# Axial attention with relative positions: earlier strings, a band matmul for sums of relative vectors, and one block for qkv

**Trace summary.** The page is one execution under the profiler, slowest core; times in us unless marked ns, Lnnn a source line. Parts: engine busy times, 40 slices in busy tenths (PEclk is TensorE's granted clock), DMA queues, the critical chain, the costliest instruction groups (busy, mean ns, idle before and its releaser), DMA issues. The chain is left out here.

```text
span 4408.1 us, 87610 instructions
## 1 busy us (share of the span) xinstructions
PE 3289.6 (75%) x37253; PEld 2391.6 (54%) x37253; DVE 2627.3 (60%) x3451; ACT 2171.5 (49%) x3130; POOL 252.6 (6%) x457
## 2 busy tenths in 40 slices
PE   1188884402578987898789878987898789878986
PEld 0055553001235776567666756675667566756675
DVE  5989895575975554456455545554555455545554
ACT  1145454001004666566556655665566556655665
POOL 0000000001011100110011001100110011001100
PEclk7588886756789999999899989998999899989998
DMA  4000001052003311321132114211321132113211
GB/s 118 0 2 2 2 2 41 11 123 60 0 12 94 75 46 31 86 64 46 38 98 65 48 32 100 65 49 36 77 73 46 31 77 73 46 31 96 72 46 39
DMA packets 154671, 226.45 MB, mean 51 GB/s; under 512 B 124268, under 2 KB 128752, under 8 KB 137808
## 3 DMA queue, kind: packets, MB, share of 16 engines
q1 hardware_dynamic: 140816, 185.09, 16.6%
q0 software_dynamic: 13440, 35.40, 3.5%
HBM read 158.12 MB, written 24.83 MB: 42 GB/s over the span
## 5 line engine op out<-in xcount | busy, mean ns | idle before, releaser
L493 PE MATMUL a_lg_ps<-a_rmat,a_strings 96*128 96x512 f32 x256 | 166.4, 799 | 63.8 <-ACT a_strings L425 45.1
L450 ACT COPY a_pt<-a_turn_ps 128x512 f32<-128x512 f32 x128 | 69.2, 587 | 188.2 <-PE a_turn_ps L504 188.2
L1659 DVE TENSOR_TENSOR e3s_wta<-e3s_hats 128x640 f32<-128x640 f32 x204 | 153.9, 820 | 8.4 <-PE e3s_turn_ps L1460 8.4
L1659 DVE TENSOR_TENSOR e5s_wta<-e5s_hats 128x640 f32<-128x640 f32 x204 | 153.7, 821 | 8.3 <-PE e5s_turn_ps L1460 8.3
L1659 DVE TENSOR_TENSOR e6s_wta<-e6s_hats 128x640 f32<-128x640 f32 x204 | 153.8, 820 | 8.0 <-PE e6s_turn_ps L1460 8.0
L1564 ACT COPY e6s_wsel<-e6s_turn_ps 120x1024 f32<-120x1024 f32 x136 | 136.3, 1021 | 44.2 <-PE e6s_turn_ps L1460 44.1
L1659 DVE TENSOR_TENSOR e4s_wta<-e4s_hats 128x640 f32<-128x640 f32 x204 | 154.0, 821 | 6.2 <-PE e4s_turn_ps L1460 6.2
L1564 ACT COPY e3s_wsel<-e3s_turn_ps 120x1024 f32<-120x1024 f32 x136 | 136.0, 1020 | 43.7 <-PE e3s_turn_ps L1460 43.6
L1564 ACT COPY e2s_wsel<-e2s_turn_ps 120x1024 f32<-120x1024 f32 x136 | 136.2, 1021 | 43.3 <-PE e2s_turn_ps L1460 43.3
L1564 ACT COPY e1s_wsel<-e1s_turn_ps 120x1024 f32<-120x1024 f32 x136 | 135.9, 1020 | 43.8 <-PE e1s_turn_ps L1460 43.7
L1564 ACT COPY e4s_wsel<-e4s_turn_ps 120x1024 f32<-120x1024 f32 x136 | 136.1, 1021 | 43.3 <-PE e4s_turn_ps L1460 43.0
(11 more groups left out here) (650 smaller groups left out, 7978.4 us busy)
## 6 DMA issues: line engine op xcount, KB each, us to landing
b_wb<-pixel_weights_scratch SPq DMA_DIRECT2D x36, 512.0 KB, 19.8
e0s_win<-windows_scratch SPq DMA_DIRECT2D x51, 320.0 KB
e4s_win<-windows_scratch SPq DMA_DIRECT2D x51, 320.0 KB
e1s_win<-windows_scratch SPq DMA_DIRECT2D x51, 320.0 KB
e2s_win<-windows_scratch SPq DMA_DIRECT2D x51, 320.0 KB
e5s_win<-windows_scratch SPq DMA_DIRECT2D x51, 320.0 KB
e6s_win<-windows_scratch SPq DMA_DIRECT2D x51, 320.0 KB
e3s_win<-windows_scratch SPq DMA_DIRECT2D x51, 320.0 KB
```

Source lines behind the costliest of these rows:

```text
L450: act.copy(pt[:, 4 * k:4 * k + 4, :], turn_ps[:, k % 2, :].rearrange("p (m n) -> p m n", n=P)).then_inc(turned_copied, 1)
L493: pe.matmul(lg_ps[:, e % 2, :], strings[0:96, e * P:(e + 1) * P], rmat[0:96, e * CH:(e + 1) * CH], start=True, stop=True).then_inc(lg_read ...
L1659: step = dve.tensor_tensor(view(to, a * 40, [[WIN, m], [Q, WR], [1, Q]]), view(hat, 0, [[HATS, m], [1, WR], [0, Q]]), view(hat, WR + Q * a ...
```

**Old kernel.**

- time, median of 3 runs: 4410.71 us (4402.01 to 4411.08)
- profiled execution: time, span: 4410.28 us, 4408.1 us
- mean granted TensorE clock: 0.874
- TensorE matmul busy: 3289.6 us (75%)
- VectorE busy: 2627.3 us (60%)
- ScalarE busy: 2171.5 us (49%)
- start of the qkv matmuls (L182): 26.03 us
- first VectorE work on relative vectors (L304): 71.81 us
- first VectorE work of tile 0 (L558): 173.53 us
- last row maximum, before the tail of the tiles (L572): 666.63 us

**Computes.**

```python
def _bn(x, gamma, beta, axes):
    m = jnp.mean(x, axes, keepdims=True)
    v = jnp.var(x, axes, keepdims=True)
    return (x - m) * jax.lax.rsqrt(v + EPS) * gamma.reshape(shp) + beta.reshape(shp)

N, C, H, W = x.shape                      # x here is the group norm of the input, one group per channel
gp = C // G                               # G = 8 groups
xh = jnp.transpose(x, (0, 3, 1, 2)).reshape(N * W, C, H)
qkv = _bn(jnp.einsum('bci,oc->boi', xh, w_qkv), g_qkv, b_qkv, (0, 2)).reshape(N * W, G, 2 * gp, H)
q, k, v = qkv[:, :, :gp // 2], qkv[:, :, gp // 2:gp], qkv[:, :, gp:]
emb = relative[:, (ki - qi + K - 1).reshape(-1)].reshape(2 * gp, K, K)
q_emb, k_emb, v_emb = emb[:gp // 2], emb[gp // 2:gp], emb[gp:]
qr = jnp.einsum('bgci,cij->bgij', q, q_emb) * 0.1
kr = jnp.swapaxes(jnp.einsum('bgci,cij->bgij', k, k_emb), 2, 3) * 0.1
qk = jnp.einsum('bgci,bgcj->bgij', q, k)
stacked = _bn(jnp.concatenate([qk, qr, kr], axis=1), g_sim, b_sim, (0, 2, 3))
sim = jax.nn.softmax(stacked.reshape(N * W, 3, G, H, H).sum(axis=1), axis=-1)
sv = jnp.einsum('bgij,bgcj->bgci', sim, v)
sve = jnp.einsum('bgij,cij->bgci', sim, v_emb) * 0.1
out = _bn(jnp.concatenate([sv, sve], axis=1).reshape(N * W, 2 * C, H), g_out, b_out, (0, 2))
out = out.reshape(N, W, C, 2, H).sum(axis=3)
```

**Change tried.** The instance norm ahead of qkv moves into the qkv block and is applied in two halves. Statistics of qkv are read from the PSUM banks, each before ScalarE copies the bank out. For the relative vectors, a 127 x 4 transposed copy is loaded; its terms are spread over 128 columns and multiplied by a 127 x 64 band of ones on TensorE, in place of ten reductions over 64 x 64 windows on VectorE. In the tiles, strings of tile t+2 are turned into `lg_ps` after the values of tile t were weighed, and ScalarE copies them out then; before, strings of tile t+1 were turned into `back_ps` at the start of iteration t, right ahead of the logits of that tile.

```diff
@@ attention_qkv
-    instance_norm(nc, st, x[:, :], gx[:, :])
+    gstats, gmv, rstd = st.sb("gstats", [P, NCH, 6]), st.sb("gmv", [P, 2]), st.sb("grstd", [P, 1])
...
             pe.wait_ge(loads, 16 * 9)
             for k in range(2 * NCH):
                 hf, c = divmod(k, NCH)
+                if k < NCH:
+                    pe.wait_ge(normed, c // 4 + 1)
                 if k >= 4:
                     pe.wait_ge(done, k - 3)
+                    pe.wait_ge(taken, k - 3)
...
         @block.scalar
         def _(act):
+            act.wait_ge(gready, 1)
+            act.activation(rstd[:, :], rstd[:, :], ACT.Sqrt).then_inc(groot, 1)
             for k in range(2 * NCH):
                 act.wait_ge(mm, k + 1)
+                act.wait_ge(taken, k + 1)
...
         @block.vector
         def _(dve):
+            for c in range(NCH):
+                last = dve.bn_stats(gstats[:, c, :], x[:, c * CH:(c + 1) * CH])
+            link(dve, last)
+            link(dve, dve.bn_aggr(gmv[:, :], gstats[:, :, :]))
+            dve.tensor_scalar(rstd[:, :], gmv[:, 1:2], EPS, None, ALU.add).then_inc(gready, 1)
+            dve.wait_ge(groot, 1)
+            link(dve, dve.reciprocal(rstd[:, :], rstd[:, :]))
+            for c in range(2):
+                part = slice(c * HW // 2, (c + 1) * HW // 2)
+                dve.tensor_scalar(gx[:, part], x[:, part], gmv[:, 0:1], rstd[:, 0:1], ALU.subtract, ALU.mult).then_inc(normed, 1)
+            for k in range(2 * NCH):
+                hf, c = divmod(k, NCH)
+                dve.wait_ge(mm, k + 1)
+                dve.bn_stats(stats[:, hf, c, :], banks[:, k % 4, :]).then_inc(taken, 1)
+            dve.wait_ge(taken, 2 * NCH)
+            dve.wait_ge(done, 2 * NCH)
             for hf in range(2):
-                dve.wait_ge(done, NCH * (hf + 1))
-                flat = qkv[:, hf, :, :].rearrange("p w h -> p (w h)")
-                for c in range(NCH):
-                    link(dve, dve.bn_stats(stats[:, hf, c, :], flat[:, c * CH:(c + 1) * CH]))
                 link(dve, dve.bn_aggr(mv[:, hf, :], stats[:, hf, :, :]))
@@ attention_scales_and_core: sums of the relative vectors
-            sp.dma_start(rel[:, :, :].rearrange("p a b -> p (a b)"),
-                         for_rows(ins["relative"].rearrange("(z a) b -> z (a b)", z=1), P)).then_inc(rel_loaded, 16)
+            sp.dma_start(relt[:, :], ins["relative_t"]).then_inc(rel_loaded, 16)
+            sp.dma_start(band[:, :], ins["band"]).then_inc(rel_loaded, 16)
...
-            dve.wait_ge(rel_loaded, 16)
-            for side in range(2):
-                for k, (a, b) in enumerate(((0, 0), (0, 1), (1, 1))):
-                    link(dve, dve.tensor_tensor(relsq[:, side * 3 + k, :], rel[:, side * 2 + a, :], rel[:, side * 2 + b, :], ALU.mult))
-                for c in range(2):
-                    link(dve, dve.tensor_reduce(rows[:, side * 5 + c, :], rel_ij(relf, side * 2 + c), AX.X, ALU.add))
-                for k in range(3):
-                    link(dve, dve.tensor_reduce(rows[:, side * 5 + 2 + k, :],
-                                                rel_ij(relsq[:, :, :].rearrange("p a b -> p (a b)"), side * 3 + k), AX.X, ALU.add))
+            dve.wait_ge(rel_loaded, 32)
+            link(dve, dve.tensor_copy(view(terms[:, :], 0, [[5, 2], [1, 2]]), view(relt[:, :], 0, [[2, 2], [1, 2]])))
+            for k, (a, b) in enumerate(((0, 0), (0, 1), (1, 1))):
+                link(dve, dve.tensor_tensor(view(terms[:, :], 2 + k, [[5, 2]]), view(relt[:, :], a, [[2, 2]]), view(relt[:, :], b, [[2, 2]]), ALU.mult))
+            dve.tensor_copy(spread[:, :, :], view(terms[:, :], 0, [[1, 10], [0, P]])).then_inc(widened, 1)
+            for half_rows in range(2):
+                dve.wait_ge(summed, half_rows + 1)
+                link(dve, dve.tensor_copy(rows[:, 5 * half_rows:5 * half_rows + 5, :],
+                                          turn_ps[:, half_rows, 0:5 * H].rearrange("p (k h) -> p k h", h=H)))
             dve.wait_ge(tiles_loaded, 16 * 2 * TILES)
...
+            pe.wait_ge(rel_loaded, 32)
+            pe.wait_ge(widened, 1)
+            for k in range(10):
+                step = pe.matmul(turn_ps[:, k // 5, k % 5 * H:(k % 5 + 1) * H], spread[:, k, :], band[:, :], start=True, stop=True)
+                if k % 5 == 4:
+                    step.then_inc(summed, 1)
@@ attention_scales_and_core: the tiles
             def keep_strings(t):
                 act.wait_ge(strung, t + 1)
                 act.wait_ge(lg_ready, 8 * t)
-                act.copy(strings[0:96, :], back_ps[0:96, :, :].rearrange("p a f -> p (a f)")).then_inc(strung_copied, 1)
+                act.copy(strings[0:96, :], lg_ps[0:96, :, :].rearrange("p a f -> p (a f)")).then_inc(strung_copied, 1)
...
             string(1)
+            keep_strings(1)
             exponent(0)
             for t in range(TILES):
-                if t + 1 < TILES:
-                    keep_strings(t + 1)
...
                 act.wait_ge(sv_done, t + 1)
                 act.copy(sv_sb[:, :], turn_ps[:, 0, 0:64 * CG]).then_inc(sv_copied, 1)
+                if t + 2 < TILES:
+                    keep_strings(t + 2)
                 act.wait_ge(back, 2 * t + 1)
...
             def turn_strings(t):
                 pe.wait_ge(scaled, 4 * (t + 1))
                 if t:
-                    pe.wait_ge(kept, 2 * (t - 1))
+                    pe.wait_ge(lg_used, 8 * t)
                 for e, first in enumerate(STRINGS):
-                    step = pe.transpose(back_ps[0:96, e // 4, e % 4 * P:(e % 4 + 1) * P], row[:, first:first + 96], ident[:, :])
+                    step = pe.transpose(lg_ps[0:96, e // 4, e % 4 * P:(e % 4 + 1) * P], row[:, first:first + 96], ident[:, :])
...
             def turn_back(t):
                 pe.wait_ge(rel_copied, t + 1)
-                if t + 1 < TILES:
-                    pe.wait_ge(strung_copied, t + 2)
+                if t:
+                    pe.wait_ge(kept, 2 * t)
...
             make_logits(0)
+            turn_strings(1)
             for t in range(TILES):
                 if t + 1 < TILES:
-                    turn_strings(t + 1)
                     make_logits(t + 1)
                 turn_probs(t)
                 relate(t)
                 weigh_values(t)
+                if t + 2 < TILES:
+                    turn_strings(t + 2)
                 turn_back(t)
```

More of the change, by code:

```diff
@@ L134, in attention @@
             qt = st.sb("qt", [P, TILES, 8, H])
-            rel = st.sb("rel", [P, 8, 2 * H - 1])
-            attention_scales_and_core(nc, st, x, qt, rel, o_sb, rs, ins, scratch)
+            attention_scales_and_core(nc, st, x, qt, o_sb, rs, ins, scratch)
         with ExitStack() as ctx:
@@ L144, in attention_qkv @@
     gx = st.sb("gx", [P, HW])
-    instance_norm(nc, st, x[:, :], gx[:, :])
+    gstats, gmv, rstd = st.sb("gstats", [P, NCH, 6]), st.sb("gmv", [P, 2]), st.sb("grstd", [P, 1])
+    gready, groot, normed = st.sem("gready"), st.sem("groot"), st.sem("normed")
     wq, qkv = st.sb("wq", [P, 2, P]), st.sb("qkv", [P, 2, W, H])
@@ L152, in attention_qkv @@
     prep, avgd, root, rooted, stored = (st.sem(n) for n in ("prep", "avgd", "root", "rooted", "stored"))
-    affine = st.sem("affine")
+    affine, taken = st.sem("affine"), st.sem("taken")
     link = Link(st.sem("link"))
@@ L226, in bn_finish, with attention_scales_and_core @@
     link(dve, dve.tensor_copy(mo[:, 0:1], mo[:, 3:4]))
-def attention_scales_and_core(nc, st, x, qt, rel, o_sb, rs, ins, scratch):
+def attention_scales_and_core(nc, st, x, qt, o_sb, rs, ins, scratch):
     R = 2 * H - 1
[L231 to L239, removed]
     sums = st.sb("sums", [P, 2, 5, TILES])
@@ L253, in attention_scales_and_core @@
     early = f0[:, :, :].rearrange("p a b -> p (a b)")
-    relsq = early[:, 0:6 * R].rearrange("p (k r) -> p k r", k=6)
-    rows = early[:, 6 * R:6 * R + 10 * H].rearrange("p (k h) -> p k h", k=10)
+    rows = early[:, 0:10 * H].rearrange("p (k h) -> p k h", k=10)
+    spread = early[0:R, 10 * H:10 * H + 10 * P].rearrange("p (k r) -> p k r", k=10)
+    relt, band, terms = st.sb("relt", [R, 4]), st.sb("band", [R, H]), st.sb("terms", [R, 10])
+    widened, summed = st.sem("widened"), st.sem("summed")
     mx = st.sb("mx", [P, H])
@@ L2045, in layout @@
         "g_sim": a["L0_conv_g_sim"], "b_sim": a["L0_conv_b_sim"],
-        "g_out": a["L0_conv_g_out"], "b_out": a["L0_conv_b_out"], "relative": a["L0_conv_relative"],
+        "g_out": a["L0_conv_g_out"], "b_out": a["L0_conv_b_out"], "relative_t": rel[0:4].T,
+        "band": ((np.arange(2 * H - 1)[:, None] >= i) & (np.arange(2 * H - 1)[:, None] <= i + H - 1)).astype(np.float32),
         "rel_v": vemb, "rel_qk": relqk.reshape(96, -1),
```

**Effect.** Faster: a run takes 0.58% less time than it did.

The changed kernel takes 4382.64 us (4382.04 to 4384.43, 4 runs) against 4410.9 us in the same comparison: 28.3 us less, ratio 0.9942 with a 95% interval of 0.9924 to 0.9959. Forecast were 4374 us (4357 to 4391).

The account below looks back on a forecast made before the run. VectorE was taken to bound the preparation and the 16 attention tiles, chaining its passes and waiting for TensorE between logit-bank reads. 4410.7 - 13 - 24, with 0 for the strings, gave 4373.7, predicted as 4374 us, range 4357 to 4391.

Parts of the forecast that it names:

- One block for qkv: Preparation: qkv matmuls begin 8.5 us earlier, statistics run beside the evictions, saving some 5 us; together -13 us.
- Band matmul: Preparation: ten reductions of 4.4 us go, scale sums then wait for the last qkv tile; -24 us.
- The way to a slower kernel that was named: Low clock in every tile, plus qkv load slowed by tiny descriptors until the old reductions' end: 4416 us; slower 0.02.
- Strings two tiles ahead: Attention tiles: both logit banks full when VectorE arrives, the next six waits depend on the granted clock; taken as 0.
- the -24 for the upper level: Attention tiles: estimated saving over 15 tiles if the granted clock is 1.0 throughout, -24 us.

**Why the prediction was right in direction and size, and 8 us too low.**

**The main cause of the gain is the preparation.** VectorE's first work in tile 0 starts at 134.73 us and not at 173.53, 38.8 us earlier, and the kernel with both parts of the preparation but the old order of strings takes 4373.42 us, 34.7 us below the kernel before.

**One block for qkv, forecast -13 us: right.** The step was that the loads of the weights no longer wait for the normalisation and that the statistics no longer follow the copies out of PSUM. The matmuls start at 16.94 us and not at 26.03, and the first step behind the statistics comes 13.9 us earlier. With this part alone the first of the 16 tiles (tile 0) started 14.0 us earlier. The start had been put at 17.5 us, and the rest of the sum was close.

**Band matmul, forecast -24 us: right.** The step was that the scale sums would then wait for the last qkv tile. Ten reductions of 4.42 us and six small products on VectorE went, 46 us together; what was won is only the part up to the landing of that tile. In the kernel before:

```profile
67.77 0.33 SPq L278 DMA_DIRECT2D a_rel<-relative  x1
...
72.79 8.87 DVE L306 TENSOR_REDUCE a_f<-a_rel 128x64 f32<-128x4096 f32 x2
81.69 13.33 DVE L308 TENSOR_REDUCE a_f<-a_f 128x64 f32<-128x4096 f32 x3
...
96.03 8.88 DVE L306 TENSOR_REDUCE a_f<-a_rel 128x64 f32<-128x4096 f32 x2
104.94 13.33 DVE L308 TENSOR_REDUCE a_f<-a_f 128x64 f32<-128x4096 f32 x3
```

The landing was forecast some 3 us after the last issue; VectorE began at 79.51 us, 2.8 us after that issue ended at 76.69. Of the 38.8 us by which the scale sums moved, 14.1 came from the qkv block (the first load of this part was issued at 53.67 us and not at 67.77) and 24.7 from here; with the band matmul alone tile 0 started 24.5 us earlier. The way to a slower kernel that was named, small loads that hold up the qkv tiles, did not come about: the tiles were issued in 21.83 us, against 21.81 before.

**Strings two tiles ahead, forecast 0: wrong size.** This is the step that failed. The prediction named the right mechanism: both logit banks full when VectorE comes, the other six matmuls of a tile dependent on TensorE's granted clock, and a longer idle piece on TensorE ahead of the reads. It then took 0 as if tiles at either clock level would cancel, with nothing that showed it. In fact no tile of the changed kernel kept the full clock, against 4 of 16 before. The 16 stretches, each from the first bank read to the row maximum, grew from 146.99 to 155.01 us, 8.0 us in all. That is net: the wait for one of the first two banks, 3.3 us in six tiles before, did go. With this part alone the stretches grew by 6.1 us and the kernel took 4417.23 us against 4408.15; with this part alone put back, the kernel gained 34.7 us and not 28.3. So what the runs showed in place of "0" is +6 to +9 us. In a tile before that kept the full clock, the first two logit matmuls lay right ahead of the reads and took 1.98 of the last 3.3 us; in a tile after, they were done early and TensorE idled 2.90 us in one piece. Three matmuls whose result nothing reads, put into that piece in 15 of the 16 tiles, brought twelve of 16 tiles to the full clock and the kernel to 4351.65 us, 56.5 us below the kernel before. That the idle piece lowers the clock rests on this run; the same three matmuls elsewhere in the tile were not tried.

One estimate of this step was off as well. A stretch at the lower level throughout took some 10.7 us and one at the upper 7.55, so that 15 tiles at the lower level would cost about 24 us and not 18; the -24 for the upper level holds within 1 us.

The Trainium skill, "TensorE: Matmul & The Clock Gate", section "Part 1: The HAM clock gate (the "warmup" mystery)", says of the engine that "the default state is throttled, and activity releases the throttle". The traces agree: with the gap empty the clock was 0.51 in the reads of one tile, with the gap filled 1.00 in those of another. The same page of the Trainium skill, section "A second HAM failure mode: psum-queue depth-cycling", describes a matmul kernel whose short pauses between groups over PSUM banks make the clock go back and forth. Here too the pause came from waiting for a PSUM bank; in these two tiles it was 2.90 us long at the clock of 0.51 and 0.25 us at 1.00.

**The sum.** -13 and -24 and 0 gave 4374 us. The local figures are -38.8 up to tile 0 and +8.0 in the tiles, -30.8 together, and 28.3 us were measured. The 2.5 us between them are less than executions of one kernel differ: the kernel before ran in 4397.6 to 4417.5 us in 19 runs of one comparison and in 4414.5 to 4423.2 us in 7 of another. The range was kept because the missed term was small beside the two that held.

**What to carry to other kernels.**

When VectorE waits for TensorE to refill PSUM banks, ask what TensorE does just before: matmuls pulled earlier, off a wait that seems to be on the path, can leave it idle in one long piece, and here its clock was then halved for all or part of the stretch that matters. Before moving work ahead, look at the granted clock in the windows of that stretch in all turns of the loop, and count the turns at each level rather than assuming that they cancel. When long work on an engine that runs its steps one after another is removed, only the time up to the landing of the next input is won, here 24.7 of 46 us, so find that landing first.

**What the runs showed of the hardware that was not expected.**

- Work whose result nothing reads made the kernel faster: three matmuls in each of 15 tiles, 2.74 us of TensorE time in one of them, took 26.7 us off the 16 stretches.
- The full clock just before a pause does not carry over it. In one tile of the changed kernel the clock was 1.00 from 399.6 to 403.0 us, with TensorE busy for only 1.06 us of it, and 0.51 from 403.6 to 409.8 us, although TensorE was busy throughout. In the 3.3 us ahead of the first read the clock was 1.00 in ten of its 16 tiles, and in none did it stay so through the reads; in the kernel before it was 1.00 in four, and in all four it stayed.
- The statistics instruction took 0.70 us on 512 columns from a PSUM bank, and 0.695 us from SBUF in the kernel before, so a read from PSUM costs VectorE no more of its own time.
- The same code took up to 17 us more in one execution than in another: the unchanged stages behind the tiles 3737.6 to 3754.3 us in seven profiled executions, each of another kernel. It is not only a matter of the kernel, as the kernel before as a whole ran in 4397.6 to 4423.2 us over all its comparisons.
